# A one-core Mamba, attention and expert kernel: a compact projection, attention tiles with the keys on the partitions, and elementwise work placed on ScalarE and GpSimd instead of VectorE

## The chip, the core and the metric

The kernel runs on one core of one Trainium2 chip. The metric is the device time of one execution in microseconds (us). Each core has TensorE (PE in the rows), VectorE (DVE), ScalarE (ACT), GpSimd (POOL) and SyncE (SP), which here only issues transfers. Each engine takes its instructions in the order of its own program and waits on semaphores.

## What is computed

The input x has the shape (32, 128, 64, 22): 32 samples, 128 channels, 64 rows of 22 positions. All of it is float32. Cut to its core, for each sample:

```
x = x + L0(groupnorm(x))        # 64 sequences of length 22, 128 channels
  L0, in both directions d:     # Mamba: 256 inner channels, 16 states
    xi, z = split(x @ in_w.T)
    xc  = silu(causal_conv4(xi) + conv_b)
    dt, B, C = split(xc @ xproj_w.T, [8, 24])       # 8 + 16 + 16 columns
    dt  = softplus(dt @ dt_w.T + dt_b)
    h   = exp(dt * A) * h + dt * xc * B             # along the 22 positions
    y   = (sum_states(h * C) + xc * D) * silu(z) @ out_w.T
  L0  = layernorm(concat(y_f, y_b) @ fuse_w.T) * ln_w + ln_b
t = tokens(x)                   # 1408 tokens of 128 channels
t = t + attn(layernorm(t))      # scores_ij = w2 . tanh(f_i + g_j + b1) + b2, 16 heads,
                                # only j < i; w = exp(scores) / row sum; w @ x
t = t + experts(layernorm(t))   # softmax router, the best 2 of 8, gate-weighted
```

## The kernel before, in words

**Samples and passes.** `body(n, prev, cur)` is one pass: it does the Mamba scans of sample n together with the late part of sample n-1 (its last attention tiles and two of its expert blocks). A start-up body projects the first unit, `body(0)` has no previous sample, the loop `Fori(1, 32)` has 31 passes, and `body(32)` has only the rest of the last sample. Each body ends with a barrier.

**The scans.** A sample has 3 chunks of 22, 21 and 21 sequences and 2 directions: 6 units. A unit has 16 steps `K`, so a sample has 96; a step covers 16 inner channels times 8 states on the 128 partitions, two state halves `j`. For each step, `exp(K, j)` on ScalarE writes exp(dt A) to PSUM, `dbu(K)` on GpSimd multiplies dt·xc (`RR`) with B (`BR`), `scan(K, j)` on VectorE runs the recurrence (`HS`), and `con(K)` on VectorE multiplies with C, which lies spread out in PSUM (`HC`). TensorE sums over states (`add`), and VectorE gates (`gate`). `DBU` and `HS` have two buffers, the PSUM for exp(dt A) has one, so `exp(K, j)` needs `scan(K-1, j)` and `dbu(K)` needs `scan(K-2, 1)`. dt and dt·xc of a unit go to DRAM (`hand`, jobs `store`) and come back spread over the partitions (`RR`, jobs `load`: for each step one transfer of each of the two, 192 in a pass).

**The projections of the next unit** run beside the scans. `x1, x2, x3` make xc. `dt1` multiplies xc with `w_dt`, which is xproj and dt_w folded together (4 matmuls of 256 inner channels), `dt2` on VectorE adds the bias and cuts at 80 in a second instruction, `e` and `l` on ScalarE take exp and ln(1 + .), `sp` on VectorE takes the larger of the two, and `du` on GpSimd multiplies with xc. `b1` multiplies xc with `w_bc`, whose columns repeat each of the 16 state columns over 16 partitions, and `b2` copies the result to `BR`. `c` does the same for C at the start of a unit.

**Attention.** A pass `p` holds one query tile of 128 tokens on the partitions and up to 512 keys: 16 tanh instructions (`th`), 4 groups of score matmuls (`score`), one exp (`aexp`), a mask on the diagonal tile (`mask`, GpSimd), a transposition on TensorE (`turn`), a copy by VectorE (`fetch`, into `ET`); then `sum` multiplies with the normalised tokens `XH`, and `scale` divides.

**Norms and experts.** `yn`, `xh` and `x3n` on VectorE make the three normalised tiles, `rank` on VectorE compares 8 router logits with each other in 5 instructions.

**What sets the order.** `plan()` lists all these as jobs: engine, an assumed duration, a due time in units of steps, what they follow, and which of three shared PSUM banks they take. `arrange()` plays them through a list scheduler, and the order found is the fixed program of each engine. An instruction that waits therefore holds back everything behind it on its engine.

## Time and profile before

| | |
|---|---|
| median of 3 runs (15378.24 to 15405.87) | 15403.98 us |
| profiled execution, its own time | 15424.69 us |
| its span, first to last instruction | 15423.0 us |
| busy: VectorE, TensorE, ScalarE, GpSimd | 13877.8, 13418.6, 11227.7, 7674.7 us |
| granted TensorE clock, mean | 0.942 |
| moved by the DMA engines | 1751.31 MB, 39.5% of their time on the main queue |

Busy time counts an instruction from its start to its end. It therefore holds what an instruction waits inside itself, and for TensorE the matmuls overlap, so that its figure is not a share of its peak. "Idle before" in a row is the time that the engine stood still just ahead of these instructions, with what ended it.

### The profile page before, as it was taken

What the parts mean: (1) busy time and instruction counts of PE and PEld (TensorE: products, weight loads), DVE (VectorE), ACT (ScalarE), POOL (GpSimd) and SP (SyncE); (2) the same over time, 40 slices, a digit from 0 to 9 for tenths busy, and PEclk for the clock granted to TensorE, in tenths of its full rate; (3) what the DMA queues carried; (4) which work ended last, traced back from release to release, by engine and by line L of the source; (5) the groups of instructions that cost most, each with busy time, mean ns of one, the idle gap of its engine ahead of it and who ended that gap; (6) DMA issues with size and microseconds to landing.
All of it is one profiled execution on the core that took longest, in us unless ns stands there. A gap on an engine that the chain in (4) does not pass through costs nothing. (4 is left out here: it accounts for less than half of the span.)

```text
span 15423.0 us, 205065 instructions
## 1 busy us (share of the span) xinstructions
PE 13418.6 (87%) x65468; PEld 5769.8 (37%) x65468; DVE 13877.8 (90%) x19364; ACT 11227.7 (73%) x20814; POOL 7674.7 (50%) x4170
## 2 busy tenths in 40 slices
PE   6888888888888888888888888888888888888888
PEld 2333333333333333333333333333333333333333
DVE  7998999998999999999999989999998999889995
ACT  4777777767777677777777777777777777677776
POOL 4544455444554455555555545555544555445552
PEclk8999999999999999999999999999999999999998
DMA  4433344434343434444443434434433334333441
GB/s 119 120 114 112 114 115 121 113 113 116 112 119 114 113 115 116 115 118 114 114 115 114 120 109 116 116 115 119 116 114 112 113 115 118 112 113 114 114 119 54
DMA packets 989144, 1751.31 MB, mean 114 GB/s; under 512 B 70426, under 2 KB 967107, under 8 KB 987972
## 3 DMA queue, kind: packets, MB, share of 16 engines
q1 hardware_dynamic: 987972, 1736.82, 39.5%
q8 instruction: 596, 9.76, 0.3%
q14 instruction: 576, 4.72, 0.1%
HBM read 1527.98 MB, written 208.61 MB: 113 GB/s over the span
## 5 line engine op out<-in xcount | busy, mean ns | idle before, releaser
L671 POOL TENSOR_TENSOR DBU<-RR,BR 128x924 f32<-128x924 f32 (+1 forms) x3072 | 6712.2, 2186 | 6199.2 <-DVE HS L1050 5866.4
L1050 DVE TENSOR_TENSOR_SCAN HS<-ps,DBU 128x484 f32<-128x484 f32 (+1 forms) x6144 | 6711.1, 1120 | 568.7 <-ACT ps L711 530.2
L760 ACT ACTIVATE THS<-GR,FC 128x384 f32<-128x384 f32 (+11 forms) x10752 | 5760.2, 597 | 314.5 <-PE ps L908 282.2
L711 ACT ACTIVATE ps<-RR,aneg 128x462 f32<-128x462 f32 (+1 forms) x6144 | 3840.9, 631 | 2442.1 <-DVE HS L1050 2031.1
L1061 DVE TENSOR_TENSOR HC<-HS,ps 128x924 f32<-128x924 f32 (+1 forms) x3072 | 3467.3, 1130 | 287.5 <-PE ps L838 126.3
L857 PE MATMUL ps<-HC,sel 128*32 128x484 f32 (+1 forms) x12288 | 2933.3, 599 | 196.8 <-DVE HC L1061 196.3
L908 PE MATMUL ps<-THS,w2b 128*32 128x512 f32 (+8 forms) x21504 | 2652.3, 510 | 326.5 <-ACT THS L760 313.7
L857 PEld LDWEIGHTS ps<-HC,sel 128*32 128x32 f32 x12288 | 713.6, 114 | 1936.6 <-issue 1428.7
L869 PE MATMUL ps<-XP,w_conv 128*128 128x462 f32 (+1 forms) x3088 | 1406.5, 599 | 26.1 <-DVE G L1095 20.4
L908 PEld LDWEIGHTS ps<-THS,w2b 128*32 128x32 f32 x21504 | 548.4, 111 | 1604.8 <-ACT THS L760 869.9
L838 PE MATMUL ps<-XC,w_bc 128*128 128x462 f32 (+1 forms) x1536 | 861.7, 718 | 272.8 <-issue 193.0
L869 PEld LDWEIGHTS ps<-XP,w_conv 128*128 128x128 f32 x3088 | 577.3, 197 | 767.0 <-issue 684.9
L991 PE MATMUL ps<-ew,X3T 128*128 128x512 f32 x1408 | 796.7, 649 | 68.9 <-DVE PR L1238 28.9
L884 PE MATMUL ps<-XC,w_dt 128*128 128x462 f32 (+1 forms) x1544 | 706.2, 580 | 61.1 <-DVE XC L1082 34.0
L729 ACT ACTIVATE TH<-ps 128x462 f32<-128x462 f32 (+1 forms) x772 | 426.1, 552 | 422.9 <-PE ps L870 159.5
L893 PE MATMUL ps<-XC,w_bc 128*128 128x462 f32 (+1 forms) x1544 | 701.5, 581 | 31.5 <-ACT GR L787 25.1
L1004 PE MATMUL ps<-ident,PR 128*128 128x128 f32 x5632 | 703.6, 280 | 0.0
L680 POOL TENSOR_TENSOR SP<-DT,XC 128x462 f32<-128x462 f32 (+1 forms) x386 | 502.9, 1319 | 386.6 <-DVE DT L1115 386.6
L1004 PEld LDWEIGHTS ps<-ident,PR 128*128 128x128 f32 x5632 | 676.6, 197 | 0.0
L929 PEld LDWEIGHTS ps<-XH,ET 128*128 128x128 f32 x4224 | 524.6, 197 | 314.6 <-issue 119.0
L929 PE MATMUL ps<-XH,ET 128*128 128x129 f32 x4224 | 573.9, 287 | 73.3 <-DVE ET L1122 39.2
L838 PEld LDWEIGHTS ps<-XC,w_bc 128*128 128x128 f32 x1536 | 360.6, 247 | 711.0 <-issue 711.0
(138 smaller groups left out, 12551.9 us busy)
## 6 DMA issues: line engine op xcount, KB each, us to landing
RR<-hand SPq DMA_DIRECT2D x4096, 231.0 KB
RR<-hand SPq DMA_DIRECT2D x2056, 242.0 KB
hand<-DT SPq DMA_DIRECT2D x128, 462.0 KB, 6.1
hand<-SP SPq DMA_DIRECT2D x128, 462.0 KB, 6.3
hand<-DT SPq DMA_DIRECT2D x65, 484.0 KB, 2.9
hand<-SP SPq DMA_DIRECT2D x65, 484.0 KB, 2.9
XL<-in_x SPq DMA_DIRECT2D x33, 704.0 KB, 4.7
XB<-in_x SPq DMA_DIRECT2D x64, 256.0 KB, 5.7
```

The source lines that it names most:

```text
L671: pool.tensor_tensor(DBU[:, K % 2, :, 0:w], RR[:, K // 2 % 2, 1, g % 2, 0:w].unsqueeze(1).broadcast_to([P, NSH, w]), BR[:, u % 2, :, 0:w], ...
L711: act.activation(ps[:, DA_BANK + j, 0:w].rearrange("p (s v) -> p s v", v=V)[:, :, 1:V], RR[:, K // 2 % 2, 0, g % 2, 0:w].rearrange("p (s v ...
L760: act.activation(THS[:, t % RING, 0:L], GR[:, a:a + L], ACT.Tanh, bias=FC[:, 16 * it + 4 * q + r:16 * it + 4 * q + r + 1]).then_inc(th_att, 1)
L838: last = pe.matmul(ps[:, C_BANK + j, 0:w], w_bc[:, d, k, NSH + j, :], XC[:, u % 2, k, 0:w], start=(k == 0), stop=(k == H2 - 1))
L857: last = pe.matmul(ps[32 * t:32 * t + 32, Y_BANK, 0:w], sel[:, par, :], HC[:, (2 * b + i) % NHC, j, 0:w], start=False, stop=(2 * r + i) % ...
L869: pe.matmul(o, w_conv[:, d, t, h * P:(h + 1) * P], taken(d, c, t), start=(t == 0), stop=False)
L908: pe.matmul(ps[32 * q:32 * q + 32, S, 0:L], w2b[:, r, :], THS[:, (t + q) % RING, 0:L], start=(r == 0), stop=(r == 3), skip_group_check=Tru ...
L929: last = pe.matmul(ps[:, A, 0:P + 1], ET[:, jt * P:(jt + 1) * P], XH[:, jt, :], start=(jt == 0), stop=(jt == it))
L991: pe.matmul(ps[:, A, 0:4 * P], X3T[:, k * P:(k + 1) * P], ew[:, 4 * e:4 * e + 4, :].rearrange("p e n -> p (e n)"), start=True, stop=True). ...
L1004: pe.matmul(o, PR[:, e, :], ident[:, :], start=False, stop=False)
L1050: dve.tensor_tensor_scan(HS[:, K % 2, j, 0:w], ps[:, DA_BANK + j, 0:w], DBU[:, K % 2, j, 0:w], 0.0, ALU.mult, ALU.add).then_inc(scan_done, 1)
L1061: dve.tensor_tensor(HC[:, K % NHC, :, 0:w], HS[:, K % 2, :, 0:w], ps[:, C_BANK:C_BANK + NSH, 0:w], ALU.mult).then_inc(hc_done, 1)
```

## The change

**Projection.** `w_bc` and the folded `w_dt` go. `cp1` multiplies xc with the 40 columns of xproj (2 matmuls), `cp2` (ScalarE) copies the 40 rows to `CP`, whose 41st row is 1. From `CP`, `dt1` is one matmul with `w_dt` (bias included), `c` is one matmul for each state half with the 0/1 matrix `sel_c`, and B goes to DRAM (`bs`) and back, spread (`bl`, two transfers).

**Softplus** is now relu(v) + ln(1 + exp(-|v|)): `dt2` is two ScalarE instructions, and `sp` an addition on GpSimd.

**Attention.** A pass is one key tile on the partitions against the queries of a block (3, 4 or 4 tiles). The exp lies ready for `sum`, so `turn` and `fetch` go. A pass of the loop still has 21 attention passes, with 336 tanh instructions over 126,720 columns and 21 exps over 8,448, as before. The part of a sample that is left to the next body starts at tile 5 instead of 6.

**To GpSimd:** `ow` (OB times lnw), `xh`, `x3n`, and three instructions of `rank`. VectorE keeps `ge` and the reduction of `rank`. `yn` on VectorE is now one instruction for each tile that also adds from PSUM.

```diff
-                        add(("dt1", u, h), "pe", 1.9, at + 6 + h, ("x3", u, 1), old and ("store", u - 1, 1) or None,
-                            h and ("dt1", u, 0) or None, frees=("dt2", u, h))
-                        add(("dt2", u, h), "dve", 0.9, at + 7 + h, ("dt1", u, h))
-                        add(("sp", u, h), "dve", 0.57, at + 9 + 0.2 * h, ("l", u))
-                        add(("b1", u, h), "pe", 1.9, at + 10 + h, ("x3", u, 1), h and ("b1", u, 0) or None,
-                            not first and u >= 2 and ("dbu", NG * (u - 1) - 1) or None, frees=("b2", u, h))
-                        add(("b2", u, h), "act", 0.56, at + 10.5 + h, ("b1", u, h))
+                        add(("dt1", u, h), "pe", 0.95, at + 7.2 + h, ("cp2", u), h and ("dt1", u, 0) or None,
+                            frees=("dt2", u, h))
+                        add(("dt2", u, h), "act", 1.1, at + 7.6 + h, ("dt1", u, h), h and ("dt2", u, 0) or None,
+                            old and ("store", u - 1, 1) or None)
+                        add(("sp", u, h), "pool", 1.3, at + 9.6 + 0.2 * h, ("l", u), h and ("sp", u, 0) or None)
+                        add(("du", u, h), "pool", 1.3, at + 10 + 0.2 * h, ("sp", u, h), h and ("du", u, 0) or None)
...
+                    add(("cp1", u), "pe", 1.9, at + 6, ("x3", u, 1), frees=("cp2", u))
+                    add(("bs", u), "sp", 1.0, at + 7.5, ("cp2", u), not first and u >= 2 and ("dbu", NG * (u - 2)) or None)
+                    add(("bl", u), "sp", 3.0, at + 11.5, ("bs", u), not first and u >= 2 and ("dbu", NG * (u - 1) - 1) or None)
...
-                for lo, hi, its in spans:
-                    ps_ = [p for p in range(NP) if passes[p][1] in its and (passes[p][1] != 6 or prev)]
+                spans = [(0, 6, 1, True), (7, 50, 2, True), (55, 64, 0, False), (71, 95, 1, False)]
+                for lo, hi, b, old in spans:
+                    ps_ = [p for p in range(NP) if passes[p][0] == b and (p < OLDP) == old]
...
                             for j in range(NSH):
-                                for k in range(H2):
-                                    last = pe.matmul(ps[:, C_BANK + j, 0:w], w_bc[:, d, k, NSH + j, :], XC[:, u % 2, k, 0:w],
-                                                     start=(k == 0), stop=(k == H2 - 1))
-                                last.then_inc(c_ready, 1)
+                                pe.matmul(ps[:, C_BANK + j, 0:w], sel_c[:, j, :, :].rearrange("p s l -> p (s l)"),
+                                          CP[:, 0:w], start=True, stop=True).then_inc(c_ready, 1)
...
+                            act.activation(SP[:, h, 0:w], o, ACT.Abs)
+                            act.activation(DT[:, h, 0:w], o, ACT.Relu).then_inc(dt_in, 1)
                         if what == "e":
-                            act.activation(SP[:, h, 0:w], SP[:, h, 0:w], ACT.Exp).then_inc(e_done, 1)
+                            act.activation(SP[:, h, 0:w], SP[:, h, 0:w], ACT.Exp, scale=-1.0).then_inc(e_done, 1)
...
+                        if what == "bl":
+                            sp.wait_ge(st_b, 16 * (u - U0 + 1))
+                            if not first and u >= 2:
+                                sp.wait_ge(dbu_done, NG * (u - 1))
+                            for j in range(NSH):
+                                sp.dma_start(BR[:, u % 2, j, 0:w],
+                                             hand_b[u % 2, SS * j:SS * (j + 1), 0:w].unsqueeze(1).broadcast_to([SS, DL, w])
+                                             ).then_inc(ld_b[u % 2], 16)
...
+                        if what == "sp":
+                            pool.wait_ge(sp_ready, H2 * (u - U0) + h + 1)
+                            pool.tensor_tensor(DT[:, h, 0:w], DT[:, h, 0:w], SP[:, h, 0:w], ALU.add).then_inc(dt_done, 1)
...
+                            then(pool.tensor_tensor(cmp4, cmp4, earlier[...].unsqueeze(1).broadcast_to([P, nt, EXPERTS, EXPERTS]),
+                                                    ALU.mult))
+                            then(pool.tensor_tensor(cmq4, cmp4, cmp4.rearrange("p t e f -> p t f e"), ALU.subtract))
+                            pool.tensor_tensor(cmq4, cmq4, behind[:, :].unsqueeze(1).unsqueeze(3)
+                                               .broadcast_to([P, nt, EXPERTS, EXPERTS]), ALU.add).then_inc(rank_done, 1)
```

**How the order moves.** On GpSimd in a pass of the loop, in the first unit, where the next unit's softplus falls. Before, `DBU` is the job `dbu`, `SP<-DT,XC` is `du`, `rs` a root of a norm, `EX` a mask:

```order
L671 TENSOR_TENSOR DBU<-RR,BR 128x968 x4
L680 TENSOR_TENSOR SP<-DT,XC 128x484 x2
L686 TENSOR_TENSOR EX<-EX,below 128x128
L671 TENSOR_TENSOR DBU<-RR,BR 128x968 x4
L692 TENSOR_TENSOR rs<-va,mhalf 128x4
L671 TENSOR_TENSOR DBU<-RR,BR 128x968 x6
```

In the changed kernel, the same place (`DT<-DT,SP` is `sp`, the three `PR` are `rank`, `X` from T is `x3n`):

```order
L777 TENSOR_TENSOR DBU<-RR,BR 128x968
L754 TENSOR_SCALAR X<-T,mv,rs 128x128 x4
L784 TENSOR_TENSOR DT<-DT,SP 128x484 x2
L791 TENSOR_TENSOR SP<-DT,XC 128x484 x2
L777 TENSOR_TENSOR DBU<-RR,BR 128x968 x3
L762 TENSOR_TENSOR PR<-PR,earlier 128x256
L764 TENSOR_TENSOR PR<-PR 128x256
L765 TENSOR_TENSOR PR<-PR,behind 128x256
L777 TENSOR_TENSOR DBU<-RR,BR 128x968 x15
```

Between two `dbu` there stood three instructions and one, and now there stand eight and three.

On ScalarE, in the second unit of a pass of the loop, around the ln of the softplus. Before, L711 is `exp`, L735 `e`, L741 `l`, THS is `th`, L768 `aexp`, L811 copies an output tile:

```order
L711 ACTIVATE ps<-RR,aneg 128x22x21 x2
L760 ACTIVATE THS<-GR,FC 128x384
L735 ACTIVATE SP<-SP 128x462
L760 ACTIVATE THS<-GR,FC 128x384
L741 ACT_TABLE_LOAD
L741 ACTIVATE SP<-SP 128x462 x2
L768 ACT_TABLE_LOAD
L768 ACTIVATE EX<-ps,b2c 128x384
L760 ACTIVATE THS<-GR,FC 128x384 x3
L811 ACTIVATE X<-ps 128x128
L711 ACTIVATE ps<-RR,aneg 128x22x21
```

In the changed kernel (L823 is `exp`, L861 and L862 are `dt2`, L867 `e`, L873 `l`):

```order
L823 ACTIVATE ps<-RR,aneg 128x22x21
L884 ACTIVATE THS<-GR,FC 128x512 x2
L861 ACTIVATE SP<-ps 128x462
L862 ACTIVATE DT<-ps 128x462
L867 ACTIVATE SP<-SP 128x462
L873 ACT_TABLE_LOAD
L873 ACTIVATE SP<-SP 128x462 x2
L935 ACTIVATE X<-ps 128x128
L892 ACT_TABLE_LOAD
L892 ACTIVATE EX<-ps,b2c 128x512
L884 ACTIVATE THS<-GR,FC 128x512 x6
L823 ACTIVATE ps<-RR,aneg 128x22x21
```

Between the last `exp` ahead of this and the next one stand 17 instructions now, and 12 stood before. The program of a pass has the same number of table loads as before.

## Rows read from the trace of the kernel before

**Rows 1.** Busy us by stretch: one pass of the loop, the first sample, the last body.

```profile
core 0: us, PE busy (x) PEld busy (x) DVE busy (x) ACT busy (x) POOL busy (x), PEclk, DMA share, GB/s
5251.30:5726.20 474.90, 415.02 (x2044) 179.04 (x2044) 434.38 (x603) 350.62 (x650) 239.53 (x130) 0.95 0.41 115
93.00:503.30 410.30, 324.18 (x1208) 122.67 (x1208) 387.30 (x479) 230.25 (x412) 231.69 (x120) 0.87 0.46 131
15226.00:15423.00 197.00, 145.38 (x845) 70.28 (x843) 41.49 (x127) 127.34 (x238) 6.30 (x9) 0.80 0.01 5
```

**Rows 2.** DMA issues: destination and source, count, KB each, us to landing.

```profile
hand<-SP SPq DMA_DIRECT2D x128, 462.0 KB, 6.3
```

**Rows 3.** VectorE by line, whole span: busy us, mean ns, idle before, releasers.

```profile
L1050 DVE TENSOR_TENSOR_SCAN HS<-ps,DBU 128x484 f32<-128x484 f32 (+1 forms) x6144 | 6711.1, 1120 | 568.7 <-ACT ps L711 530.2 <-POOL DBU L671 37.3
L1061 DVE TENSOR_TENSOR HC<-HS,ps 128x924 f32<-128x924 f32 (+1 forms) x3072 | 3467.3, 1130 | 287.5 <-PE ps L838 126.3 <-issue 89.7 <-DVE HS L1050 1.7
L1107 DVE TENSOR_SCALAR DT<-ps,dtb 128x462 f32<-128x462 f32 (+1 forms) x386 | 266.1, 689 | 2.5 <-PE ps L884 2.5
L1110 DVE TENSOR_SCALAR SP<-DT 128x462 f32<-128x462 f32 (+1 forms) x386 | 357.9, 927 | 13.2
L1115 DVE TENSOR_TENSOR DT<-DT,SP 128x462 f32<-128x462 f32 (+1 forms) x386 | 254.7, 700 | 3.8 <-ACT SP L741 2.6
L1122 DVE COPY ET<-ps 128x384 f32<-128x384 f32 (+3 forms) x672 | 379.2, 564 | 124.7 <-PE ps L918 121.9
L1146 DVE SCALAR_TENSOR_TENSOR YN<-OB,rs,lnw 128x128 f32<-128x128 f32 x352 | 223.7, 692 | 1.1 <-POOL rs L692 1.1
L1165 DVE TENSOR_SCALAR XH<-T,mv,rs 128x128 f32<-128x128 f32 x352 | 156.7, 505 | 0.7 <-POOL rs L692 0.7
L1192 DVE TENSOR_SCALAR X<-T,mv,rs 128x128 f32<-128x128 f32 x352 | 132.4, 434 | 14.7 <-DMA out<-X 12.3 <-POOL rs L692 2.2
L1217 DVE TENSOR_TENSOR PR<-LG 128x256 f32<-128x256 f32 (+1 forms) x96 | 101.2, 1054 | 0.0
L1218 DVE TENSOR_TENSOR PR<-PR,earlier 128x256 f32<-128x256 f32 (+1 forms) x96 | 38.6, 402 | 3.3
L1152 DVE TENSOR_TENSOR T<-YN,ps 128x512 f32<-128x512 f32 (+1 forms) x96 | 61.6, 642 | 11.7 <-PE ps L949 8.5
L1132 DVE SCALAR_TENSOR_TENSOR T<-ps,rc,T 128x128 f32<-128x128 f32 x352 | 123.6, 351 | 12.3
```

**Rows 4.** Timeline, two equal instructions of VectorE and one of GpSimd.

```profile
5213.85 0.41 DVE L1110 TENSOR_SCALAR SP<-DT 128x484 f32<-128x484 f32 x1
5219.09 2.16 POOL L671 TENSOR_TENSOR DBU<-RR,BR 128x924 f32<-128x924 f32 x1 [1.56 <-DVE HS L1050]
5219.59 1.93 DVE L1110 TENSOR_SCALAR SP<-DT 128x484 f32<-128x484 f32 x1
```

**Rows 5.** GpSimd by line, whole span.

```profile
L671 POOL TENSOR_TENSOR DBU<-RR,BR 128x924 f32<-128x924 f32 (+1 forms) x3072 | 6712.2, 2186 | 6199.2 <-DVE HS L1050 5866.4 <-issue 255.4 <-DMA RR<-hand 40.5
L680 POOL TENSOR_TENSOR SP<-DT,XC 128x462 f32<-128x462 f32 (+1 forms) x386 | 502.9, 1319 | 386.6 <-DVE DT L1115 386.6
L686 POOL TENSOR_TENSOR EX<-EX,below 128x128 f32<-128x128 f32 x352 | 160.7, 456 | 612.5 <-ACT EX L768 612.5
```

**Rows 6.** ScalarE by line, whole span.

```profile
L760 ACT ACTIVATE THS<-GR,FC 128x384 f32<-128x384 f32 (+11 forms) x10752 | 5760.2, 597 | 314.5 <-PE ps L908 282.2 <-DVE FC L1179 18.8 <-PEq L1271 8.9
L741 ACT ACT_TABLE_LOAD x193 | 247.6, 1283 | 3.4
L748 ACT ACTIVATE BR<-ps 128x462 f32<-128x462 f32 (+1 forms) x386 | 207.8, 547 | 6.7 <-PE ps L893 5.3
```

**Rows 7.** TensorE by line, whole span.

```profile
L838 PE MATMUL ps<-XC,w_bc 128*128 128x462 f32 (+1 forms) x1536 | 861.7, 718 | 272.8 <-issue 193.0 <-DVE HC L1061 58.3 <-PEq L1271 21.5
L884 PE MATMUL ps<-XC,w_dt 128*128 128x462 f32 (+1 forms) x1544 | 706.2, 580 | 61.1 <-DVE XC L1082 34.0 <-DVE DT L1107 26.5 <-ACT X L811 0.6
L918 PE MATMUL ps<-ident,EX 128*128 128x128 f32 x2112 | 377.2, 291 | 88.6 <-POOL EX L686 51.2 <-DVE DT L1107 24.0 <-issue 5.9
```

## Predicted before the run

> **What bounds the kernel now.** I read the stretches first: a pass of the loop, the first sample, the last body [rows 1]. The last body begins at 15226 and the loop at 503.3, so the 31 passes take (15226 - 503.3)/31 = 474.9 us each, 95% of the span; 93 us lie ahead of the first sample, which takes 410.3, and the last body takes 197.0. Together that is 15423 us. In one pass VectorE is busy 434.4 of 474.9 us, TensorE 415.0, ScalarE 350.6, GpSimd 239.5. VectorE is the bound, with TensorE close, and it stands still for 40.5 us in a pass.
>
> The lines of VectorE [rows 3] say what fills it. Scan and contraction are 6711.1 + 3467.3 us, over 32 samples 318 us each, or 1.12 + 1.12 + 1.13 = 3.37 us for each of 96 steps. The other 116 us are the work that this change goes for. The same rows name the idle time: a scan waits for the exp of ScalarE 530.2 us (16.6 in a sample), for GpSimd's product 37.3 us (1.2), a contraction for the C matmuls and for "issue" just after the barrier 126.3 + 89.7 (6.7), the copy of a transposed tile 124.7 (3.9). Some 12 us a pass are spread over small waits.
>
> The timeline [rows 4] shows why cheap instructions cost VectorE so much. The same cut at 80, 484 columns, takes 0.41 us at 5213.85, and 1.93 us at 5219.59. The second began while a GpSimd product ran (5219.09 to 5221.25), and it ended just after that one did. Its mean is 0.927 us [rows 3]. The SBUF page of the Trainium skill ("SBUF — State Buffer", "Who interferes with whom") says that the two engines share a pair of ports under an exclusive lock and that whichever comes second stands still until the first has finished; this trace agrees, by the pair 0.41 and 1.93 us.
>
> **What VectorE loses** [rows 3]. From the softplus 266.1 + 357.9 + 254.7 = 878.7 us. The copies of transposed tiles, 379.2. The three normalised tiles, 223.7 + 156.7 + 132.4 = 512.8. Of the ranking, the equality (101.2) and two passes over the comparison (38.6 each, the second one has no row) = 178.4. The addition of x (61.6) is replaced by 352 instructions of 128 columns that read PSUM; the row nearest to them is the division in `scale`, which also reads PSUM and two other operands, 351 ns, so 123.6. Net: 878.7 + 379.2 + 512.8 + 178.4 + 61.6 - 123.6 = 1887 us, or 59.0 us in a sample. Busy time goes from 434.4 to 375.4 us in a pass. These prices hold the time spent blocked, which is right, since it leaves with the instructions.
>
> **What the others get.** ScalarE: 386 copies go (207.8), 772 instructions of the same size reading PSUM come (0.547 each, 422), and 193 copies (106): +10 us in a sample, 361 in all [rows 6]. The number of table loads stays. Tanh and exp columns are equal in number. TensorE: the C matmuls are halved (861.7/2), dt and B likewise (706.2/2 each, B taken as dt), the transpositions go (377.2): 431 + 353 + 353 + 377 = 1514 us, 47 in a sample, so 368 [rows 7]. GpSimd: 386 additions at 1.32 us, 704 tiles at the 0.456 us of the mask, which has the same 128 columns, 96 products at about 1.3, 288 steps of the ranking of up to 256 columns at 0.65 (2.8 ns a column by the row of 462) = 509 + 321 + 125 + 187 = 1142 us, 36 in a sample, so 275 [rows 5]. SyncE: 12 loads and 6 stores a pass more, beside 192 loads; the DMA share is 0.41 [rows 1] and would be about 0.41 x 1.06 x 475/433 = 0.48. B's way through DRAM has from the due time 7.5 steps to 16; a store of twice 231 KB lands in 6.3 us [rows 2], and a step takes over 4 us. I cost it at nothing, covered by these steps. Without this cover the first product of each unit would wait some 6 us, 36 a pass.
>
> So three engines are at 375, 368 and 361 us. No one of them can give a pass of 400 by itself. The time is 375.4 plus what VectorE waits.
>
> **The waits, new.** VectorE has only 51 us of other work left in a pass (375 less 3.37 x 96 = 324), half a microsecond a step, where it had 1.15. So there is less with which to fill a late exp or a late product.
> *ScalarE.* Around the ln of a unit, in the order shown, there lay between two `exp` 6 tanh or exp of 0.6 us, one `e`, two ln, two loads of 1.28 us and a copy: with [rows 6] some 8 us. Now it is 8 tanh of wider tiles (0.7), one exp, `dt2`, `e`, two ln, two loads: some 12 us. That is the worst place, and most units change less. The bounds are 16.6 us as now and 16.6 + 6 x 4 = 40. I take 28, the middle.
> *GpSimd.* A product may start at `scan(K-2, 1)` and is needed at `scan(K, 0)`. Between these lie two contractions and two scans, 1.13 x 2 + 2.24 = 4.5 us; it takes 2.19 itself [rows 5], so 2.3 us are covered. In the order shown, 4 tiles, 2 additions and 2 products stand together: 4 x 0.456 + 4 x 1.32 = 7.1 us, 4.8 beyond the cover. Every unit has such a group, of at least 4 x 1.32 = 5.3 (3 beyond); all of them in a pass add up to about 27 us without other cover. The bounds are 1.2 us (all covered, as now) and 27. I take 15, since half a microsecond a step of other work lies between.
> *TensorE.* C needs 4 matmul instructions where it had 8, and the transpositions are gone: 6.7 becomes 5, 3.9 becomes 0, and the rest 10.
> Sum: 28 + 15 + 5 + 10 = 58 us idle, a pass of 375.4 + 58 = 433.4 us.
>
> **The ends.** The first sample loses its softplus (27 us) and some 7/11 of the tile work, about 40, and gets 10 of waits: 380. The last body is attention and experts; ScalarE's tanh are its longest part. It has 79,360 columns instead of 88,320, at 5760.2/(32 x 126720) = 1.42 ns each 13 us fewer [rows 6]: 183. The start gets 27 small GpSimd instructions and two late loads, an estimate of 4 us: 97. Total 97 + 380 + 31 x 433.4 + 183 = 14095. The profiled execution took 15424.7 and the median is 15404.0, 21 less. So 14,070 us.
>
> **The rivals.**
> 1. *The idle share stays.* If the order keeps VectorE at 434.4/474.9 = 91.5%, a pass takes 375.4/0.915 = 410.4 us: 97 + 365 + 31 x 410.4 + 183 - 21 = 13,350. For it speaks that the same planner ordered both programs, and that TensorE is relieved. Against it speak the groups on GpSimd and the smaller filling.
> 2. *Groups and gaps in full.* Neither is covered: 40 + 27 + 5 + 10 = 82, a pass of 457 us: with 395 for the first sample 14,820. It would show as scans waiting for both engines in equal parts.
> 3. *Better than the share.* Fewer blocked instructions remain and VectorE's small ones also get quicker; a pass below 405: under 13,200. Against it: GpSimd is busy for 275/433 = 64% instead of 50%, so whatever still meets it is met more often.
> 4. *Slower than before: GpSimd's queue becomes the path.* `sp` waits on GpSimd for ScalarE's ln, and each `dbu` behind it waits too. The place is the group of each unit. It decides once the passes exceed 475 us, which is 42 beyond my forecast, 7 us in each unit. A cost of 2.2 times my 36 us with nothing covered would do it: over 15,420. Against it: `du` waits at the same place now (386.6 us in all, 2 in each unit) [rows 5] and only 1.2 us a pass reach the scan. The page "GPSIMD Engine Reference" of the Trainium skill (4.1, Engine selection) speaks against this change: it gives elementwise work to VectorE, GpSimd being about half as fast on two inputs. The rows agree on the ratio: 1.319 us for the product against 0.70 for the blocked maximum of VectorE [rows 3, 5].
>
> **Chances.** My forecast, 13,750 to 14,400: 0.40. Rival 1: 0.25. Rival 2: 0.22. Rival 3: 0.07. Rival 4: 0.05, and 0.01 that nothing measurable comes. The range that should hold the time 8 times in 10 takes in rival 1 and most of rival 2: 13,340 to 14,720. About 0.2% (31 us) is what a measurement can tell from no change. Faster by more: 0.94, within it: 0.01, slower: 0.05.
>
> **What would show it.** In the profile after: VectorE busy near 375 us a pass; its scan, contraction and PSUM reads at unchanged means; scans waiting for GpSimd some 15 us and for ScalarE some 28 us a pass; `sp` and `du` near 1.32 us, the 128-column tiles on GpSimd near 0.46; TensorE near 368. I am wrong if GpSimd's tile instructions cost far more than the mask, if B arrives late (GpSimd waiting for a transfer to BR), or if ScalarE at 361 us has stretches without pause in which VectorE idles.

## The result and the profile after

The changed kernel takes 15,005.53 us (14,990.05 to 15,018.52, 4 runs), the kernel before in the same rounds 15,404.92. The ratio is 0.9728, with a 95% interval of 0.9712 to 0.9743. It is some 400 us faster (399 by the two medians, 419 by the ratio); the forecast was 1,334 us faster (14,070 us), and the range ended at 14,720. The sign was right, the size was not.

The first part of the page after, busy time with its share of the span and the instructions of each engine:

```profile
span 14988.3 us, 194829 instructions
PE 12607.6 (84%) x61036; PEld 5069.4 (34%) x61036; DVE 12333.0 (82%) x16438; ACT 11406.6 (76%) x21393; POOL 8910.4 (59%) x5671
```

The stretches that answer to [rows 1], with the same columns: one pass of the loop, the first sample, the last body.

```profile
5112.00:5573.30 461.30, 392.61 (x1934) 157.25 (x1937) 385.91 (x514) 356.53 (x669) 277.82 (x175) 0.91 0.44 125
97.00:495.40 398.40, 302.66 (x1100) 101.26 (x1099) 357.81 (x416) 240.93 (x429) 252.44 (x146) 0.84 0.48 140
14796.00:14988.00 192.00, 135.79 (x804) 66.51 (x804) 27.41 (x95) 118.79 (x238) 21.73 (x29) 0.79 0.02 5
```

The timeline has one instruction that stands once in each pass; its first and last start give the mean pass, (14335.1 - 495.4)/30 = 461.3 us:

```profile
L655 SPq FUSED_REGOPS  x31: 97/98/114, 495.4 to 14335.1; - x31
```

So a pass went from 474.9 to 461.3 us. VectorE's busy time in it fell by 48.5 us (434.4 to 385.9), and its idle time rose from 40.5 to 75.4. Some 35 of the 48.5 us were given back as waiting. What VectorE waited for is in its lines, which answer to [rows 3]:

```profile
L1163 DVE TENSOR_TENSOR_SCAN HS<-ps,DBU 128x484 f32<-128x484 f32 (+1 forms) x6144 | 6747.0, 1123 | 1393.6 <-ACT ps L823 1272.3 <-POOL DBU L777 106.7
L1174 DVE TENSOR_TENSOR HC<-HS,ps 128x924 f32<-128x924 f32 (+1 forms) x3072 | 3466.2, 1131 | 155.3 <-issue 42.6 <-PE ps L979 29.1 <-PE ps L961 2.3
L1186 DVE TENSOR_TENSOR G<-ps,G 128x462 f32<-128x462 f32 (+1 forms) x384 | 245.8, 640 | 238.8 <-PE ps L979 238.3
L1219 DVE TENSOR_SCALAR rc<-ps 128x1 f32<-128x1 f32 x352 | 51.8, 147 | 171.2 <-PE ps L1041 168.8
L1237 DVE SCALAR_TENSOR_TENSOR T<-YN,rs,ps 128x128 f32<-128x128 f32 x352 | 99.5, 343 | 175.7 <-PE ps L1061 175.7
L1272 DVE TENSOR_TENSOR LP<-LG,MX 128x32 f32<-128x32 f32 (+1 forms) x96 | 40.8, 425 | 3.3
L1289 DVE TENSOR_REDUCE RK<-PR 128x32 f32<-128x256 f32 (+1 forms) x96 | 37.6, 392 | 145.6 <-ACT LP L923 140.6 <-POOL PR L765 5.0
L1290 DVE SCALAR_TENSOR_TENSOR LP<-RK,LP 128x32 f32<-128x32 f32 (+1 forms) x96 | 82.4, 858 | 3.3
```

In a sample (a 32nd) the scans wait 39.8 us for ScalarE's exp, where they waited 16.6, and 3.3 for GpSimd. TensorE is waited for 7.4 us at the gate (L1186), 5.5 at the residual (L1237) and 5.3 at the division (L1219); in the kernel before these three were 3.1, 0.3 and 1.7. The reduction of the ranking (L1289) waits 4.4 us for ScalarE, where it waited for nothing. The scan and the contraction take what they took.

The kernel before has for L1272 and L1290 these two lines:

```profile
L1204 DVE TENSOR_TENSOR LP<-LG,MX 128x32 f32<-128x32 f32 (+1 forms) x96 | 19.9, 207 | 3.3
...
L1225 DVE SCALAR_TENSOR_TENSOR LP<-RK,LP 128x32 f32<-128x32 f32 (+1 forms) x96 | 16.5, 172 | 1.1
```

One L1290 beside a product of GpSimd, in the same pass as the window above:

```profile
5377.78 4.24 POOL L777 TENSOR_TENSOR DBU<-RR,BR 128x924 f32<-128x924 f32 x2
5380.01 2.05 DVE L1290 SCALAR_TENSOR_TENSOR LP<-RK,LP 128x32 f32<-128x32 f32 x1
```

The two products run from 5377.78 to 5382.02, directly behind GpSimd's part of the ranking, and the small instruction ends 0.04 us after them. Of the 96 instructions of L1290, 63 ran beside a product and took 1,212 ns in the mean, and the other 33 took 184.

One place shows how the exp comes late. VectorE in order of time (start, duration, instruction, in brackets the idle time before it and who ended it):

```profile
5233.16 0.66 DVE L1186 TENSOR_TENSOR G<-ps,G 128x484 f32<-128x484 f32 x1 [0.60 <-PE ps L979]
5233.74 1.15 DVE L1174 TENSOR_TENSOR HC<-HS,ps 128x968 f32<-128x968 f32 x1
...
5236.01 1.16 DVE L1174 TENSOR_TENSOR HC<-HS,ps 128x968 f32<-128x968 f32 x1
5245.95 1.17 DVE L1163 TENSOR_TENSOR_SCAN HS<-ps,DBU 128x484 f32<-128x484 f32 x1 [8.79 <-ACT ps L823]
```

ScalarE in the same time:

```profile
5233.69 0.63 ACT L823 ACTIVATE ps<-RR,aneg 128x462 f32<-128x462 f32 x1
5234.26 1.32 ACT L884 ACTIVATE THS<-GR,FC 128x512 f32<-128x512 f32 x2
...
5236.49 0.59 ACT L867 ACTIVATE SP<-SP 128x462 f32<-128x462 f32 x1
5237.10 1.28 ACT L873 ACT_TABLE_LOAD   x1
5238.39 1.07 ACT L873 ACTIVATE SP<-SP 128x462 f32<-128x462 f32 x2
...
5239.64 1.28 ACT L892 ACT_TABLE_LOAD   x1
5240.93 0.69 ACT L892 ACTIVATE EX<-ps,b2c 128x512 f32<-128x512 f32 x1
5241.52 3.77 ACT L884 ACTIVATE THS<-GR,FC 128x512 f32<-128x512 f32 x6
5245.19 0.63 ACT L823 ACTIVATE ps<-RR,aneg 128x462 f32<-128x462 f32 x1
```

GpSimd in the same time, the softplus's two additions and two products:

```profile
5239.06 2.31 POOL L784 TENSOR_TENSOR DT<-DT,SP 128x462 f32<-128x462 f32 x2 [0.76 <-ACT SP L873]
5241.32 2.30 POOL L791 TENSOR_TENSOR SP<-DT,XC 128x462 f32<-128x462 f32 x2
```

Between two exp of the scan stand 11 us of other work, the ln of a unit and eight tanh of the attention among it, and VectorE stands still for 8.79 us. ScalarE did not pause; it took its queue in the order that the planner had written.

Two more readings. ScalarE and GpSimd came near the estimates (356.5 for 361, 277.8 for 275). TensorE did not: 392.6 us a pass where 368 was forecast, at a granted clock of 0.91 instead of 0.95. The lines of GpSimd, to set beside [rows 5]; the last two are 128 x 128 tiles, which the prediction priced at the mask's 0.456 us:

```profile
L777 POOL TENSOR_TENSOR DBU<-RR,BR 128x924 f32<-128x924 f32 (+1 forms) x3072 | 6704.7, 2185 | 4549.8 <-DVE HS L1163 4256.1 <-issue 249.3 <-POOLq L1336 29.3
L791 POOL TENSOR_TENSOR SP<-DT,XC 128x462 f32<-128x462 f32 (+1 forms) x386 | 448.6, 1185 | 0.0
L784 POOL TENSOR_TENSOR DT<-DT,SP 128x462 f32<-128x462 f32 (+1 forms) x386 | 448.1, 1183 | 58.0 <-ACT SP L873 58.0
L754 POOL TENSOR_SCALAR X<-T,mv,rs 128x128 f32<-128x128 f32 x352 | 294.7, 850 | 3.5
L745 POOL TENSOR_SCALAR XH<-T,mv,rs 128x128 f32<-128x128 f32 x352 | 275.9, 794 | 3.5
```

Two lines of TensorE, the scores of the attention (L1027) and dt (L1014), which answers to the second of [rows 7]:

```profile
L1027 PE MATMUL ps<-THS,w2b 128*32 128x512 f32 (+8 forms) x21504 | 2790.6, 539 | 961.4 <-ACT THS L884 877.7 <-ACT DT L862 77.4 <-ACT EX L892 0.5
L1014 PE MATMUL ps<-CP,w_dt 41*128 41x462 f32 (+1 forms) x772 | 401.6, 615 | 59.5 <-ACT EX L892 39.0 <-ACT CP L852 20.5
```

### The profile page after: what moved, and what is told of

Read it like the earlier page. It is cut to its first block and busy times, and to the rows that moved or that the text cites. A ratio compares the mean times of both kernels' runs of the same rounds, so it can differ in the third digit from the quotient of the medians.

```text
span 14988.3 us, 194829 instructions
## 1 busy us (share of the span) xinstructions
PE 12607.6 (84%) x61036; PEld 5069.4 (34%) x61036; DVE 12333.0 (82%) x16438; ACT 11406.6 (76%) x21393; POOL 8910.4 (59%) x5671
## 5 line engine op out<-in xcount | busy, mean ns | idle before, releaser
L1163 DVE TENSOR_TENSOR_SCAN HS<-ps,DBU 128x484 f32<-128x484 f32 (+1 forms) x6144 | 6747.0, 1123 | 1393.6 <-ACT ps L823 1272.3
L884 ACT ACTIVATE THS<-GR,FC 128x512 f32<-128x512 f32 (+6 forms) x10752 | 5809.9, 598 | 475.4 <-PE ps L1027 442.9
L823 ACT ACTIVATE ps<-RR,aneg 128x462 f32<-128x462 f32 (+1 forms) x6144 | 3837.7, 628 | 1936.7 <-DVE HS L1163 1461.3
L1027 PE MATMUL ps<-THS,w2b 128*32 128x512 f32 (+8 forms) x21504 | 2790.6, 539 | 961.4 <-ACT THS L884 877.7
L979 PE MATMUL ps<-HC,sel 128*32 128x484 f32 (+1 forms) x12288 | 3009.2, 624 | 288.6 <-DVE HC L1174 284.5
L1027 PEld LDWEIGHTS ps<-THS,w2b 128*32 128x32 f32 x21504 | 568.4, 112 | 2337.1 <-ACT THS L884 1584.1
L1041 PE MATMUL ps<-XH,EX 128*128 128x129 f32 x4224 | 636.1, 307 | 109.8 <-DVE G L1208 56.7
L1041 PEld LDWEIGHTS ps<-XH,EX 128*128 128x128 f32 x4224 | 571.8, 215 | 281.4 <-issue 197.8
L961 PE MATMUL ps<-CP,sel_c 41*128 41x462 f32 (+1 forms) x768 | 413.7, 664 | 289.1 <-issue 240.7
L804 POOL TENSOR_TENSOR rs<-va,mhalf 128x4 f32<-128x4 f32 (+1 forms) x288 | 279.4, 970 | 481.3 <-DVE va L1151 477.3
L1303 DVE TENSOR_TENSOR PR<-ps,LP 128x512 f32<-128x512 f32 x704 | 477.8, 679 | 100.3 <-PE ps L1103 52.0
L798 POOL TENSOR_TENSOR EX<-EX,above 128x128 f32<-128x128 f32 x352 | 160.8, 457 | 635.7 <-ACT EX L892 635.7
L998 PE MATMUL ps<-XP,w_z 128*128 128x462 f32 (+1 forms) x772 | 431.9, 654 | 78.7 <-ACT DT L862 71.1
```

The lines of the kernel that those rows point to most:

```text
L823: act.activation(ps[:, DA_BANK + j, 0:w].rearrange("p (s v) -> p s v", v=V)[:, :, 1:V], RR[:, K // 2 % 2, 0, g % 2, 0:w].rearrange("p (s v ...
L884: act.activation(THS[:, t % RING, 0:width(p, q)], GR[:, start_of(p, q):edges(p)[1]], ACT.Tanh, bias=FC[:, 16 * kt + 4 * q + r:16 * kt + 4 ...
L979: last = pe.matmul(ps[32 * t:32 * t + 32, Y_BANK, 0:w], sel[:, par, :], HC[:, (2 * b + i) % NHC, j, 0:w], start=False, stop=(2 * r + i) % ...
L1027: pe.matmul(ps[32 * q:32 * q + 32, S, at:at + L], w2b[:, r, :], THS[:, (t + q) % RING, 0:L], start=(r == 0), stop=(r == 3), skip_group_che ...
L1041: last = pe.matmul(ps[:, A, 0:P + 1], EX[:, at:at + P], XH[:, kt, :], start=(kt == 0), stop=(kt == it))
L1163: dve.tensor_tensor_scan(HS[:, K % 2, j, 0:w], ps[:, DA_BANK + j, 0:w], DBU[:, K % 2, j, 0:w], 0.0, ALU.mult, ALU.add).then_inc(scan_done, 1)
```

## The experiments

Each is compared by its ratio to the kernel before, measured in the same rounds, since the kernel before itself moved between 15,405 and 15,453 us from one set of rounds to the next. A hundredth of the ratio is 154 us, or 4.8 us in each of 32 samples. Every interval is at most 0.003 to either side. On this scale the changed kernel is 419 us better than the kernel before (399 by the two medians). The letters A to C are the theories of the first four expectations; T, O and R came later. Where the text says "on the scale of the first rounds", the ratio is multiplied by 15,405. In the runs with doubled matmuls, halved tanh and halved taps each engine keeps the order of the changed kernel. In all the others the planner writes a new order, so their readings hold the edit and its order together.

**One due time.** Only the planner's number for the exp:

```
-  add(("exp", K, j), "act", 0.58, K - 0.6 + 0.3 * j, ...
+  add(("exp", K, j), "act", 0.58, K - 5 + 0.3 * j, ...
```

> One number is changed: the due time of the job exp is K - 5 instead of K - 0.6, so that the list scheduler places the exp of a scan ahead of tanh, softplus and copies whenever both are ready on ScalarE. No instruction is added or removed; only the order differs. Theory A (ScalarE's queue): in the changed kernel a scan waits for its exp 1272 us, 40 us a pass, because the exp stands behind other ScalarE instructions; with exp first this wait falls by 10 to 20 us a pass and the time to 14,400 to 14,700 us. Theory B (TensorE's clock, which the trace shows at 0.901 instead of 0.942, stretches the matmuls and so everything behind them): the order of ScalarE does not matter much, 14,900 to 15,050 us. Theory C (GpSimd's groups hold up the products): no change, 15,000 us.

Measured: 14,841.41 us, ratio 0.9615, so 1.1 hundredths (174 us) better than the changed kernel. What VectorE waited for (total, times, longest):

```profile
DVE HS L1163 <- ACT ps L823: 657.4, 419, 7.7
DVE rc L1219 <- PE ps L1041: 425.5, 132, 49.0
DVE G L1186 <- PE ps L979: 296.2, 179, 3.9
DVE G L1208 <- ACT TH L841: 237.8, 90, 4.8
```

The time lies between A's and B's. The waits for exp were halved (from 1272.3), by 615 us, and yet only 174 came out: the waits at the division grew by 257, at the gate by 58, and those for a tanh at L1208 from 42.9 by 195. The queue had its part, but a wait removed at one place was for the most part found again at another.

**The softplus back on VectorE**, three instructions for each half as before:

```
-  add(("dt2", u, h), "act", 1.1, ...      add(("sp", u, h), "pool", 1.3, ...
+  add(("dt2", u, h), "dve", 0.9, ...      add(("sp", u, h), "dve", 0.57, ...
```

> The changed kernel with its softplus as before: VectorE adds and cuts at 80 (two instructions for each half unit) and takes the maximum, ScalarE does exp and ln, GpSimd only the product; the compact projection stays. Theory A: VectorE gets 27 us a pass of work back, ScalarE loses 13 us and the exps stand behind less, so that a part of the 27 us fits into the 76 us that VectorE idles: plus 3 to 12 us a pass, 15,100 to 15,400 us. Theory B: the same work on VectorE costs most of its 27 us, 15,600 us or more, less what the clock gives. Theory C: GpSimd is relieved of 16 us a pass, so the time falls or stays, 14,800 to 15,050 us.

Measured: 15,042.27 us, ratio 0.9753: 0.25 hundredths or 39 us slower than the changed kernel, about as much as the two intervals leave open. It lies in Theory C's range and under those of A and B. VectorE's busy time rose by 901 us, and the waits for exp fell to 576.1. The edit also takes 305 us off ScalarE and 365 off GpSimd. Moving 27 us a sample off VectorE in exchange for these had bought next to nothing here.

**The tiles, the weighting and the ranking's differences back on VectorE:**

```
-  ow, xh, x3n, rank: "pool"
+  ow, xh, x3n, rank: "dve"
```

> The changed kernel with ow, xh, x3n and rank on VectorE instead of GpSimd, the same instructions on the other engine. VectorE gets about 704 tiles of 0.3 to 0.5 us, 96 products and 288 steps of the ranking, 15 to 20 us a pass. Theory A: ScalarE's order hardly changes; VectorE has 76 us a pass of idle time, but these jobs lie on chains, so 0 to 10 us a pass, 15,000 to 15,300 us. Theory B: plus 15 to 20 us a pass, 15,450 to 15,600. Theory C: faster than 15,000, since GpSimd's groups of up to 7 us in front of a product are gone.

Measured: 15,172.67 us, ratio 0.9829: 1.0 hundredth slower (156 us) for 483 us more on VectorE and 800 fewer on GpSimd. That lies in A's range, and Theory C, which expected it to be faster, fell. Of the three parts that were tried in the change's order this one paid most.

**More TensorE work:** the matmuls of C, of the compact projection and of dt issued twice, with the same result.

> The changed kernel in which the matmuls of c, cp1 and dt1 are each issued twice with the same result, so that TensorE has as many matmul columns in the projections as before (39 us a pass of work more). Theory B: the granted clock returns to about 0.94, the other matmuls get shorter, and the time falls below 15,000 us. Theory A: the clock may rise, but the time stays or grows by up to 5 us a pass (15,000 to 15,170 us), since TensorE is not what ends the waits of the scans.

Measured: 15,635.78 us, ratio 1.0131: 4.0 hundredths (621 us) slower for 878 us more of TensorE's busy time. The granted clock was 0.905, as in the changed kernel. The theory that a busier TensorE is given its clock back fell; that TensorE does not matter fell too. It is 0.71 for each microsecond added.

**Less ScalarE work, less TensorE work.** Half of each tanh left out, and two of four taps left out:

```
-  act.activation(THS[..., 0:width(p, q)], GR[:, start_of(p, q):edges(p)[1]], ...
+  act.activation(THS[..., 0:width(p, q) // 2], ...
...
-  for t in range(TAPS):
+  for t in range(0, TAPS, 2):
```

> The changed kernel with each tanh of the attention done for the first half of its columns only; the other half keeps what the buffer holds, so half of the attention's tanh is left out and nothing else, and the order of all engines is the same. ScalarE loses about 53 us of its 357 a pass. Theory A (ScalarE's queue is what VectorE waits for, and it alone): the waits of the scans for exp, 39.8 us a pass, fall to those of the kernel before (16.6) or below, and the pass shortens by as much, 23 to 30 us: 14,100 to 14,300 us. Theory T (TensorE is a bound beside VectorE, and gives back what it gets at about half its price): the waits for exp go, but waits for TensorE take half of their place, so 10 to 15 us a pass: 14,550 to 14,700. If the clock theory holds (an order that runs more freely is granted less clock), under 5 us a pass: over 14,850.

> The changed kernel with two of the four taps of the convolution's matmuls (the other two taps are left out), and nothing else. TensorE loses about 22 us a pass. Its doubled matmuls in an earlier run cost 0.51 us for each us added (20 of 39 a pass). Theory T: taking work away gives the same price, 11 us a pass, so 14,660 us (14,550 to 14,800), and ScalarE waits less for TensorE (now 877.7 us at the tanh). Theory A: TensorE costs only when it is made longer than the others, so removing gives under 3 us a pass: 14,910 or more, with the scans still waiting 1250 us or so for exp.

The pages of the two, tanh first:

```profile
PE 12338.3 (86%) x61036; PEld 4992.0 (35%) x61036; DVE 12294.3 (86%) x16438; ACT 9879.3 (69%) x21393; POOL 8912.7 (62%) x5672
```
```profile
PE 12085.6 (82%) x59492; PEld 4772.3 (32%) x59492; DVE 12322.4 (83%) x16438; ACT 11409.0 (77%) x21393; POOL 8916.3 (60%) x5671
```

Measured: 14,350.88 us, ratio 0.9284, and 14,788.45 us, ratio 0.9572. ScalarE lost 1,527 us and the kernel 684, 0.45 for each; TensorE lost 522 and the kernel 240, 0.46 for each. On the scale of the first rounds the first is 14,302 us, at the upper end of A's, but A's mechanism was not what gave it: the waits for exp fell to 844.5 only, 13 us a sample of the 21. The second is T's. So neither engine alone is the bound: in the change's order a microsecond taken off either is worth nearly half a microsecond, and one put on VectorE in the softplus's exchange cost 0.04. The clock moved too, to 0.918 and 0.891 from 0.901, and the same matmuls were busy for 269 us less in the first; these prices hold its part.

**The attention passes as before**, with the transposing matmuls and VectorE's copies, in the changed kernel:

```
-  passes = [(1, kt) for kt in range(CUT, 7)] + [(2, kt) for kt in range(NT)] ...
+  tiles = [6, 7, 8, 9, 10] + [0, 1, 2, 3, 4, 5]
+  add(("turn", p), "pe", ...)    add(("fetch", p), "dve", ...)
```

> The changed kernel with the attention passes as before (queries on the partitions, 672 copies of transposed tiles on VectorE and 2112 transposing matmuls on TensorE, tiles cut as before), while the compact projection, the softplus off VectorE and the tiles on GpSimd stay. By the prediction's prices VectorE gets back 379 us, and 122 us of waiting for the transposed tiles: 15,500 us if every microsecond of VectorE counts. If work on VectorE or TensorE counts by half, as in the runs so far (377 us come back on TensorE too), 15,250 to 15,400. A rival: the wide tanh of the new passes stand in ScalarE's queue in front of the exp, so the attention part gave nothing by itself: 14,950 to 15,050, and the scans wait for exp less than 1272 us.

Measured: 15,076.48 us, ratio 0.9753: 0.25 hundredths, 39 us. On the scale of the first rounds that is 15,024, which is the rival's: the waits for exp are a little lower, 1216.5, and the part as a whole bought next to nothing in this order. It had removed 377 us of copies and as much of transpositions.

**The same due time in the kernel before:**

> The kernel before with one number of the planner changed as in the first experiment (exp due five steps ahead instead of 0.6). There it gave 5.3 us a pass in the changed kernel. Theory A (the change made ScalarE's queue late, and this repairs it): in the kernel before, where scans wait 530 us for exp against 1272, it gives less, at most 2 us a pass: 15,340 to 15,410. Rival (an order that was poor in both): it gives as much or more, 15,240 or less, and then the comparison of the two kernels stays as it was.

Measured: 15,111.66 us, ratio 0.9773, 350 us faster than the kernel before. Theory A failed here: the order had not been spoilt by the change, it was poor in both. With exp early in both, the two kernels stand 1.6 hundredths apart, not 2.7. The waits for exp fell from 530.2 to 239.0, 9 us a sample of the 11 that came.

**All due times set anew.** The same instructions and the same work; only the table by which the planner orders them differs. The core of the edit:

```
-  exp K - 0.6    dbu K - 0.5    c NG * u - 0.5    z2 at + 12.5    z3 at + 13    score d + 0.3
+  exp K - 5      dbu K - 3      c NG * u - 3      z2 at + 9       z3 at + 11    score d - 1
-  blocks {2: 0, 0: 40, 1: 65}    late 12    experts {1: 10, 2: 54, 0: 70}
+  blocks {2: 0, 0: 38, 1: 57}    late 8     experts {1: 16, 2: 52, 0: 66}
```

> The changed kernel with thirteen due times of the planner's table set anew (exp five steps ahead, the GpSimd products three steps, the C matmuls three steps, the score matmuls a step earlier, the tanh of the gate three and a half steps earlier, blocks and experts shifted by 2 to 8 steps); every instruction and its work stay. Theory O (the order in which each engine takes its work was what held the changed kernel: engines at 85, 84 and 77% of a pass wait for each other only because of it): VectorE's share goes back to what it was before the change or above, 385.9/0.915 = 422 us a pass at best, and the time falls by half of the way there at least, 14,000 to 14,450 us. Theory R (three engines near 390 us with cross waits in every step cost 60 to 70 us a pass in any order): no better than the first experiment's 14,841 by more than 100 us.

The page and a pass of it:

```profile
PE 12153.8 (85%) x61036; PEld 5060.8 (36%) x61036; DVE 12330.6 (87%) x16438; ACT 11417.6 (80%) x21393; POOL 8876.4 (62%) x5671
```
```profile
4850.40:5289.60 439.20, 379.40 (x1906) 158.74 (x1906) 385.49 (x512) 356.19 (x668) 277.89 (x176) 0.93 0.46 131
```

Measured: 14,205.00 us, ratio 0.9198 (0.9181 to 0.9214), 5.3 hundredths or 816 us better than the changed kernel. VectorE is busy for 12,330.6 us as before this edit (12,333.0), so all of it was waiting. Theory R is refuted. What the scans waited for:

```profile
DVE HS L1163 <- ACT ps L823: 550.4, 205, 14.2
DVE HS L1163 <- POOL DBU L777: 409.5, 206, 29.6
```

The waits for exp went from 1272.3 to 550.4 us, and those for GpSimd's product rose from 106.7 to 409.5; at the gate they fell to 122.7. TensorE's busy time fell by 454 us with the same matmuls, at a granted clock of 0.925. At the 0.46 found above that would be some 209 of the 816 us, an estimate; no run parts the order from the clock that came with it.

The kernel before, with its own table set anew in the same manner:

> The kernel before with its own due times set anew in the same manner (twelve numbers; exp five steps ahead, GpSimd products five, C three, blocks and experts shifted). If the order alone kept the two kernels close, then the retimed pair stands further apart than the first pair did: the prediction's 59 us of VectorE's work a pass, less the 10 us of it that the busy time did not show, would be 48 us a pass or 1500 us; half of it is 750. Theory O: before retimed 14,900 to 15,100, and at least 600 us above the changed kernel retimed. Theory R: the distance stays 250 to 450 us, as it is for the pair shown (400) and for the pair with exp five steps ahead (270).

Measured: 14,901.16 us, ratio 0.9652, 536 us better than the kernel before. The retimed pair stands 4.5 hundredths apart, 699 us, where the pair shown stands 2.7. By these tables the order hid some 280 us of what the change is worth. One table was measured for the kernel before and two for the changed one, and none is known to be the best.

**Where in the order.** One kernel takes the new numbers within steps and units only, the other those of blocks and experts only.

> The changed kernel with only those new due times of the retimed one that lie within a unit or a step (exp, GpSimd's product, the C matmuls, x and z work, the score matmuls, GpSimd's addition); blocks and experts stay where the change has them. If one place of the order was the fault, and it lies here, nearly all of the 800 us come: 14,200 to 14,350. If the arrangement as a whole counts, about half: 14,500 to 14,700.

> The changed kernel with only the other new due times: when in a pass the three blocks of the attention, the normalised tiles and the experts are due (shifts of 2 to 8 steps). If the fault lies within the steps, this gives under 100 us: 14,900 to 15,000. If the arrangement as a whole counts, about half of the 800: 14,500 to 14,700.

Measured: 14,567.68 us, ratio 0.9429, and 14,591.52 us, ratio 0.9444: 461 and 437 us, which together are 898 where both at once gave 816. There is no one faulty place; each half of the table gives about half. They do it at different waits: those for exp are 490.5 us in the first and 979.0 in the second.

**Does a part get its price once the order is good?** The softplus on VectorE again, in the retimed order:

> The retimed changed kernel with the softplus on VectorE and ScalarE as in the kernel before (the second experiment in the good order). In the change's own order this part was worth 37 us. By the prediction it is worth 879 us of VectorE work, less the waits. Theory O (in a good order the work taken off VectorE counts): it costs at least half of the 879, 14,600 to 15,000 us. Theory R (ScalarE and GpSimd, which took the work, are needed as much): under 150 us, 14,200 to 14,350.

```profile
PE 12412.0 (85%) x61036; PEld 5109.0 (35%) x61036; DVE 13218.0 (91%) x17596; ACT 11074.5 (76%) x20621; POOL 8525.7 (59%) x5285
```

Measured: 14,570.97 us, ratio 0.9428, against 0.9198: 2.3 hundredths, 354 us, for 887 us of VectorE's busy time. It is 0.40 for each microsecond, where the same edit in the change's order cost 0.04. That is between the two expectations, and nearer to Theory O's half than to nothing. As before, ScalarE (343 us) and GpSimd (351) are relieved by it, so it is the price of the exchange.

**A softplus without its guard** (which leaves out the absolute value and the relu: exp, then ln of 1 + e):

```
-  act.activation(SP[:, h, 0:w], o, ACT.Abs)
-  act.activation(DT[:, h, 0:w], o, ACT.Relu)      ... pool.tensor_tensor(DT, DT, SP, ALU.add)
+  act.activation(SP[:, h, 0:w], ps[...], ACT.Exp)   ... ln writes DT
```

> The changed kernel with the softplus as exp, straight from PSUM, and ln(1 + e), without the absolute value, the relu and GpSimd's addition: this leaves out the guard for large values, and with it one instruction of ScalarE for each half (13 us a pass) and 12 additions of GpSimd a pass (16 us). Theory A (ScalarE's queue, 0.40 us for each us as the halved tanh showed): 5 us a pass, 14,840 us. Prediction's view (the groups on GpSimd are worth 1.2 to 27 us a pass): if GpSimd's part counts too, 10 us a pass and more, 14,700 or less. If the added copies and additions are free: 14,970 to 15,020.

Measured: 14,441.37 us, ratio 0.9351, 581 us better, for 363 us less on ScalarE and 431 less on GpSimd. The prediction's view had said 10 us a pass and more; these are 18 in a sample, for 25 us of work. With fewer jobs the planner also writes another order, and this run doesn't part the two effects.

**A second table, found apart from the first:**

> The changed kernel with another set of due times, found apart from the first (exp five steps ahead, the products one and a half, the score matmuls a step earlier, the tanh of the gate three and a half earlier, experts shifted by 2 to 4 steps, blocks by 4; C as the change has it). If the retimed order is not a lucky single one, this one comes near it: 14,150 to 14,400 us. If 14,205 is luck in one arrangement: 14,600 or more.

A pass of it; the instruction that stands once a pass; ScalarE at the ln of a unit:

```profile
4808.30:5244.00 435.70, 383.17 (x1906) 156.51 (x1906) 383.37 (x512) 354.62 (x668) 277.71 (x176) 0.93 0.46 132
```
```profile
L655 SPq FUSED_REGOPS  x31: 97/98/114, 494.6 to 13491.9; - x31
```
```profile
4940.77 1.28 ACT L873 ACT_TABLE_LOAD   x1
4942.06 1.07 ACT L873 ACTIVATE SP<-SP 128x462 f32<-128x462 f32 x2
4943.15 1.28 ACT L823 ACT_TABLE_LOAD   x1
4944.44 0.65 ACT L823 ACTIVATE ps<-RR,aneg 128x462 f32<-128x462 f32 x1
```

Measured: 14,127.51 us (14,110.27 to 14,147.38), ratio 0.9143 (0.9122 to 0.9164). This version beats both kernels and all others here, and comes a little under its range, so the retimed order is not a lucky single one. After the ln the exp of the scan is taken at once. The mean pass is (13491.9 - 494.6)/30 = 433.2 us.

## Why the prediction was wrong

**What VectorE loses** was mis-sized by a fifth: 48.5 us of busy time went from a pass where 59.0 were forecast. The lines fell by 1,768 us where 1,887 was forecast, and the busy time by 1,545 (13,877.8 to 12,333.0). Two things are missing. First, rows overlap: above, the gate (5233.16, 0.66 us) ends at 5233.82 and the contraction begins at 5233.74. An instruction that goes takes some 0.08 us less with it than its row says, and the net of 2,926 instructions makes that 7 us a sample. The prediction's own figures held this: it gives scan and contraction as 318 us a sample by busy time and as 3.37 x 96 = 324 by the means. Second, with the ranking on GpSimd the small instructions around it meet GpSimd's products, as shown above: LP<-RK,LP takes 858 ns in the mean where it took 172, LP<-LG,MX 425 where it took 207, 2.7 us a sample. Together they explain most of the 10.5 us between 375.4 and 385.9. I had reckoned that VectorE's remaining instructions keep their price.

**The waits, new** is the step that failed. It gave 58 us a pass; 75.4 came. Of the 27.9 us by which a pass was longer than forecast, 17.4 are these waits and 10.5 VectorE's work. Its terms:
- ScalarE: 28 taken, with bounds of 16.6 and 40; 39.8 measured. The place that I had named, the ln of a unit, is the one shown above. The middle of the bounds had nothing to speak for it, and the upper one had a place in the order with 12 us in it.
- GpSimd: 15 taken, 3.3 measured. The groups are there, but in the place shown the whole group (5239.06 to 5243.62) lies within the 8.79 us in which VectorE waits for exp. Where two engines are late at one instruction only the later one counts; how often a late exp hid a late product was not counted. The tiles cost 0.79 to 0.85 us each, not the 0.456 of the mask, which was one of the signs of being wrong that the prediction named: they took 571 us for 321. GpSimd's sum still came within 3 us a pass, in the main because `sp` and `du` took 1.18 instead of 1.32, 115 us less for the two.
- TensorE and the rest: 5 + 0 + 10 taken. 18 us went to the gate, the residual and the division alone, where they had been 5, and 32 with all the small waits. The C matmuls did go, from 3.9 to 0.1 us, and so did the transposed tiles.

The first two misses, 11.8 us too little and 11.7 too much, cancel, which is luck. The 17 us that are left are those of the third term.

The last term follows from a sentence that was wrong as an argument: "No one of them can give a pass of 400 by itself". That TensorE (forecast at 368) and ScalarE (361) are each under the time of a pass does not make them free. The runs with less tanh and with fewer taps gave 0.45 and 0.46 us for each microsecond taken from them. So in this fixed order, with engines at 85, 84 and 77% of a pass, each seems to be on the path for part of it. TensorE was moreover 25 us a pass over the forecast. Its granted clock was 0.91 (0.95 before), and by that ratio the 368 would be 384, an estimate that leaves 9 us open. The unchanged matmuls of the sum over states took 624 ns where they had taken 599, and those of dt, of the same columns, 615 where they had taken 580 [rows 7].

**The price of an order.** I read the rival that the idle share stays against the one that waits are added, and looked in both at instructions and bounds, never at the table that makes the order. The retimed kernels show what that left out: 816 to 901 us in the changed kernel, about twice the whole effect of the change. Rival 1 ("the same planner ordered both programs") assumed an equally good order twice. In a pass with either retimed table the idle share is 12%, for 8.5% before and 16% in the change as made, and the mean pass of the second (433.2 us) lies on the 433.4 that I forecast. That is no merit of the forecast; it says that as much waiting as I allowed can be had with this work, and that the change's own due times don't have it.

**The ends** were small and in part off: the first sample took about 402 us for 380, the last body 192 for 183, the start ended at 93.5 instead of 97. Together some 27 us.

**Rival 2** named 14,820 us, and the measured time is nearer to it than to any other. Its sign, the scans waiting for both engines in equal parts, did not come: they waited 39.8 us for ScalarE and 3.3 for GpSimd.

**Rival 4** did not come: `sp` waited 58.0 us in all, and the scans waited 106.7 for GpSimd's product. B's way through DRAM cost nothing that the trace shows, as forecast; no group of VectorE or GpSimd waits for BR.

At the ln, ScalarE's table load took 1.28 us (5237.10 to 5238.38) and the ln followed 0.01 us later. The Trainium skill, page "ScalarE: Activation LUTs", section "What ACT_TABLE_LOAD costs", states about 1283 ns for the load and about 1380 ns more for a drain. The trace agrees with the load and shows no drain here: the exp before it ended at 5237.08. By the page the two loads of the group would be 5.3 us; the rows say 2.6.

What stays open: how much of the direct softplus's 581 us is its work and how much its order; what the three parts taken back alone would have cost in an unchanged order; how much of the retimed order's gain came through the faster clock; why a microsecond of ScalarE or TensorE was worth just under a half; and what sets the granted clock, which followed neither TensorE's load nor its share.

## What to carry to other kernels

When three engines are each busy for more than three quarters of a pass, don't price work taken off one of them in full. Here it gave 0.45, 0.46 and, in the retimed order, 0.40 for each microsecond, and as little as 0.04 in the change's order. Test the others' prices by leaving some of their work out. When a change moves jobs between engines under a planner, give the planner's due times a new search before judging the change; here the order was worth twice the change, and one part of it went from 39 to 354 us in the better order. Where bounds of a wait are known and a place in the order realises the upper one, lean to the upper one; here it was the one that came.

## What the runs showed of the hardware

- Rows of VectorE that follow each other directly overlap by about 0.08 us (5233.82 and 5233.74 above), so a sum of rows overstates what removing them gives.
- GpSimd takes 0.79 to 0.85 us for a 128 x 128 subtract-and-multiply with values per partition, against 0.457 for a product of the same size (and 434 to 505 ns on VectorE [rows 3]).
- A 128 x 32 instruction of VectorE took 1,212 ns in the mean beside a product of GpSimd, and 184 without one (63 and 33 instructions of L1290).
- The mean granted clock of the span was 0.942 before, 0.901 after, 0.905 with TensorE's work increased, 0.925 and 0.928 in the two retimed orders and 0.961 in the kernel before retimed. The same 61,036 matmuls took 12,607.6 us after and 12,153.8 and 12,279.1 in the two retimed orders. With only exp early the kernel was faster at a clock of 0.896, so a shorter time does not always bring the faster clock.
